# Attention: stack refills of two heads each, value fetches in seven parts

### What is the reference?

```python
q = split(x @ Wq); k = split(x @ Wk); v = split(x @ Wv)
scale = 1.0 / math.sqrt(HD)
scores_dot = jnp.einsum('bihd,bjhd->bhij', q, k) * scale
q_amp = _amp_norm(q); k_amp = _amp_norm(k)
q_phi = math.pi * jnp.tanh(split(x @ Wqp))
k_phi = math.pi * jnp.tanh(split(x @ Wkp))
q_cos = q_amp * jnp.cos(q_phi); q_sin = q_amp * jnp.sin(q_phi)
k_cos = k_amp * jnp.cos(k_phi); k_sin = k_amp * jnp.sin(k_phi)
scores_phase = (jnp.einsum('bihd,bjhd->bhij', q_cos, k_cos)
                + jnp.einsum('bihd,bjhd->bhij', q_sin, k_sin)) * scale
scores = scores_dot + lam * scores_phase
scores = jnp.where(causal[None, None], scores, -jnp.inf)
attn = jax.nn.softmax(scores, axis=-1)
out = jnp.einsum('bhij,bjhd->bihd', attn, v).reshape(b, s, d)
return out @ Wo
```

### What does the change do?

A half of a unit's stacks was refilled by four transfers of four heads each; it is now refilled by eight transfers of two heads each. A row that is contiguous on both sides was 4 x 512 x 4 bytes = 8 KB and is now 4 KB. A fetch of a batch's features was two transfers with rows of 6 KB and 8 KB; it is now seven with rows of 2 KB, three at the first place in SyncE's order and four at the second. The bytes, the places of the refills and fetches in SyncE's order and the waits before them are the same; the semaphore counts of those who wait follow the number of transfers.

```diff
--- before.py
+++ after.py
@@ -733,7 +733,7 @@
     PT = 10 * P
     LAST = NB - 1
     FULL = 7 * T
-    STACK, KEPT = 4 * 16, 2 * 16
+    STACK, KEPT = 8 * 16, 2 * 16
     FIRST = [0, 3, 4, 1, 5, 6, 7, 2]
     TURN_OF = {b: n for n, b in enumerate(FIRST)}
 
@@ -842,7 +842,7 @@
             return tile[:, 0:6, :].rearrange("p (s n) t -> p s n t", s=2)
 
         def wait_loaded(engine, b):
-            engine.wait_ge(loaded[b % 2], (b - 1) // 2 * 32)
+            engine.wait_ge(loaded[b % 2], (b - 1) // 2 * 7 * 16)
 
         block = ctx.enter_context(nc.Block())
 
@@ -859,9 +859,9 @@
                     for s in range(2):
                         sp.wait_ge(low_ready[s], 3 * (b - 1))
                     sp.wait_ge(v_ready, b - 1)
-                at = slice(0, 3 * T) if part == 0 else slice(3 * T, FULL)
-                sp.dma_start(value_flat[b % 2][:, at],
-                             value_kept[b][:, at]).then_inc(loaded[b % 2], 16)
+                for n in (range(0, 3) if part == 0 else range(3, 7)):
+                    at = slice(n * T, (n + 1) * T)
+                    sp.dma_start(value_flat[b % 2][:, at], value_kept[b][:, at]).then_inc(loaded[b % 2], 16)
 
             def keep(b, s, part):
                 if part == 0:
@@ -877,13 +877,16 @@
 
             def stack_heads(b, q, half):
 
-                at, heads = q * UH + 4 * half, slice(4 * half, 4 * half + 4)
-                queries, keys = (scratch[b][s].rearrange("n d h t -> (n d) h t")[:, at:at + 4, :] for s in range(2))
-                sp.dma_start(stack[0][q][0:2 * FR, heads, :].bitcast(F32), queries[0:2 * FR]).then_inc(stacked[q][half], 16)
-                sp.dma_start(stack[0][q][2 * FR:3 * FR, heads, :].bitcast(F32),
-                             queries[0:FR]).then_inc(stacked[q][half], 16)
-                sp.dma_start(stack[1][q][0:FR, heads, :].bitcast(F32), keys[0:FR]).then_inc(stacked[q][half], 16)
-                sp.dma_start(stack[1][q][FR:3 * FR, heads, :].bitcast(F32), keys[0:2 * FR]).then_inc(stacked[q][half], 16)
+                for h in range(4 * half, 4 * half + 4, 2):
+                    at, heads = q * UH + h, slice(h, h + 2)
+                    queries, keys = (scratch[b][s].rearrange("n d h t -> (n d) h t")[:, at:at + 2, :] for s in range(2))
+                    sp.dma_start(stack[0][q][0:2 * FR, heads, :].bitcast(F32),
+                                 queries[0:2 * FR]).then_inc(stacked[q][half], 16)
+                    sp.dma_start(stack[0][q][2 * FR:3 * FR, heads, :].bitcast(F32),
+                                 queries[0:FR]).then_inc(stacked[q][half], 16)
+                    sp.dma_start(stack[1][q][0:FR, heads, :].bitcast(F32), keys[0:FR]).then_inc(stacked[q][half], 16)
+                    sp.dma_start(stack[1][q][FR:3 * FR, heads, :].bitcast(F32),
+                                 keys[0:2 * FR]).then_inc(stacked[q][half], 16)
 
             def refill(b, q, half):
                 if (q, half) == (0, 0):
```

### What does the profiler show before the change?

The page is one execution under the profiler, slowest core; times in us unless marked ns, Lnnn a source line. Parts: engine busy times, 40 slices in busy tenths (PEclk is TensorE's granted clock), DMA queues, the critical chain, the costliest instruction groups (busy, mean ns, idle before and its releaser), DMA issues. The chain is left out here.

```text
span 1233.9 us, 16153 instructions
## 1 busy us (share of the span) xinstructions
PE 1088.7 (88%) x5200; PEld 649.5 (53%) x5200; DVE 912.2 (74%) x1927; ACT 657.0 (53%) x1205; POOL 270.4 (22%) x300
## 2 busy tenths in 40 slices
PE   4888888976999999778788898888999979999998
PEld 1223323324776767435455555555556636766775
DVE  3878998894887876777767775776776728787776
ACT  2244444425655555487647665665755646555554
POOL 2445565640000000102312221221222120000000
PEclk9789998987999999888779998998989989999999
DMA  5000000000323122338987787778577402422330
GB/s 199 0 1 1 0 0 1 0 1 29 109 92 116 70 69 70 65 140 238 293 199 172 188 189 186 175 176 204 134 176 189 78 1 70 138 78 95 115 100 26
DMA packets 47486, 129.04 MB, mean 105 GB/s; under 512 B 6960, under 2 KB 9008, under 8 KB 40880
## 3 DMA queue, kind: packets, MB, share of 16 engines
q1 hardware_dynamic: 45360, 127.54, 38.3%
q10 hardware_dynamic: 2048, 0.53, 0.2%
HBM read 88.72 MB, written 36.70 MB: 102 GB/s over the span
## 5 line engine op out<-in xcount | busy, mean ns | idle before, releaser
L1526 DVE TENSOR_REDUCE attn_maxima<-attn_ps_p 128x1 f32<-128x512 f32 (+3 forms) x235 | 146.0, 637 | 69.6 <-PE attn_ps_p L1011 60.8
L1937 ACT ACTIVATE moe_hidden<-moe_ps_h 128x512 f32<-128x512 f32 x128 | 76.4, 597 | 146.9 <-PE moe_ps_y L1875 142.3
L1444 POOL TENSOR_SCALAR_AFFINE_SELECT attn_probs<-attn_probs 128x512 f32<-128x512 f32 x128 | 84.9, 698 | 297.2 <-ACT attn_probs L1255 297.1
L2061 DVE TENSOR_TENSOR moe_gated<-moe_ps_y,moe_gate_all 128x512 f32<-128x512 f32 x106 | 73.2, 690 | 72.3 <-issue 44.2
L1006 PE MATMUL attn_ps_p<-attn_stack 96*128 96x384 f32 (+3 forms) x341 | 119.7, 394 | 6.6 <-DVE attn_maxima L1526 6.1
L1054 PE MATMUL attn_ps_q<-attn_stack 128*128 128x128 f32 (+3 forms) x343 | 109.5, 383 | 17.8 <-DMA attn_stack<-attn_neg_max 14.7
L1526 DVE TENSOR_REDUCE attn_maxima<-attn_ps_t 128x1 f32<-128x384 f32 (+3 forms) x117 | 74.5, 637 | 42.1 <-PE attn_ps_t L1011 35.0
L601 POOL TENSOR_TENSOR rwkv_rs<-rwkv_recept,rwkv_state 128x512 f32<-128x512 f32 x64 | 75.9, 1186 | 104.9 <-DVE rwkv_state L683 102.3
L683 DVE TENSOR_TENSOR_SCAN rwkv_state<-rwkv_decay,rwkv_kv 128x512 f32<-128x512 f32 x64 | 91.5, 1430 | 3.2
L2092 DVE TENSOR_TENSOR moe_hidden_low<-moe_hidden,moe_hidden_high 128x512 fp32r<-128x512 f32 x128 | 87.8, 686 | 7.3 <-ACT moe_hidden_high L1938 7.2
L1079 PE MATMUL attn_ps_o<-attn_probs,attn_v_ones 128*32 128x512 f32 (+3 forms) x1024 | 89.5, 470 | 2.4 <-POOL attn_probs L1444 2.4
(11 more groups left out here) (272 smaller groups left out, 2606.2 us busy)
## 6 DMA issues: line engine op xcount, KB each, us to landing
moe_gate_all<-moe_gates SPq DMA_DIRECT2D x128, 256.0 KB, 5.0
attn_kept<-parts SPq DMA_DIRECT2D x32, 768.0 KB, 5.8
attn_stack<-attn_kept SPq DMA_DIRECT2D x64, 384.0 KB
attn_stack<-attn_kept SPq DMA_DIRECT2D x64, 192.0 KB
value<-attn_values SPq DMA_DIRECT2D x5, 1024.0 KB, 6.0
value<-attn_values SPq DMA_DIRECT2D x5, 768.0 KB, 8.0
attn_values<-attn_early SPq DMA_DIRECT2D x2, 1792.0 KB, 11.4
attn_values<-attn_probs SPq DMA_DIRECT2D x2, 1792.0 KB, 16.2
```

What stands on the lines that cost most here:

```text
L1444: nc.gpsimd.affine_select(out=tile, in_=tile, compare_op=ALU.is_ge, fill=0.0, base=0, pattern=[[0, 4], [1, P]], channel_multiplier=-1).the ...
L1526: nc.vector.tensor_reduce(maxima[:, u % 2, h:h + heads, t], tiles, AX_X, ALU.max).then_inc(g_free, 1)
L1937: fn(hidden[:, s, 0:T], ps_h[s][0][:], ACT.Gelu)
```

### What were the times without the change?

| what | value |
|---|---|
| time, median of 3 runs (lowest to highest) | 1237.65 us (1236.73 to 1237.89) |
| the profiled execution's own time | 1235.65 us |
| its span in the profile | 1233.9 us |
| TensorE matmul, busy | 1088.7 us (88%) |
| TensorE weight load, busy | 649.5 us (53%) |
| VectorE, busy | 912.2 us (74%) |
| ScalarE, busy | 657.0 us (53%) |
| GpSimd, busy | 270.4 us (22%) |
| DMA packets | 47486, 129.04 MB |
| DMA queue of the large transfers (q1) | 45360 packets, 38.3% of 16 engines |
| mean granted clock of TensorE | 0.927 of full speed |

### Did it help?

The kernel now needs 1.4% less time.

| what | before | after |
|---|---|---|
| time, median of 4 runs on one chip (lowest to highest) | 1237.19 us (1236.13 to 1237.89) | 1212.47 us (1211.29 to 1221.64) |
| the profiled execution's own time | 1235.65 us | 1213.49 us |
| span in the profile | 1233.9 us | 1211.7 us |

The medians are 24.7 us apart. The ratio of the runs is 0.9859 with a 95% interval of 0.9817 to 0.9900, while the ratio of the two medians is 0.9800: three of the four runs after lie within 2.2 us of each other and the fourth took 1221.64 us. So the size of the gain is less sure than its direction, 1.0 to 2.0%.

What follows compares the result with a forecast made beforehand. The prediction took TensorE to set the pace, stopped by the small transfer of negated maxima. Of 21.2 us of waits it counted 12.7 us as removed and kept about 6 us after returns: 1231.5 us, range 1220 to 1243.

Steps and rivals of the forecast that it cites:

- The small transfer waits for the bulk packet under way, so half the packet length halves its delay: Negated maxima's 8 KB transfer: some 3.6 us probably spent behind bulk packets; packets half as long make it about 1.8 us.
- 60% of 21.2 us of waits, 12.7 us, fall away: Weight loads of L1054 waiting for the negated maxima, 14 waits in 300 us: 12.7 of 21.2 us counted as removed.
- some of it returns as waits for VectorE's maxima: Behind the removed waits of TensorE stand those for VectorE's maxima, so part of the 12.7 us returns; no separate size.
- The granted clock may sink as TensorE idles less: TensorE's granted clock of 0.91 to 0.94 may sink, returning part of the 12.7 us; no separate size.
- The fixed cost of a packet may weigh more, 1250 us: Refill traffic's share goes from 0.8 towards 0.9, small transfers land 0.4 us later: 12 us over 31 halves; slower: 0.19.
- Four more issues cost 1.6 us of SyncE's time per refill, and SyncE has slack: SyncE's refill issues: four added, near 0.4 us each, 1.6 us per refill, which SyncE's slack allows.
- 6 us of gain: Whole kernel: about 6 us kept of the 12.7 us counted as removed, after what returns.
- faster: Whole kernel faster by over 0.2%: chance 0.60, against 0.21 for within 0.2% and 0.19 for slower.

### Why was the prediction wrong?

Two terms are used here. A refill is what loads half a unit's stacks again, 1152 KB. The main part is the part of the attention from the first matmul of `weigh_values` to the last: 393.2 us long before and 370.3 us after.

**The main cause.** The change made each refill of the stacks shorter on the DMA engines: for the same 1152 KB the third refill of a batch, which has these engines nearly to itself, took 7.15 us in the median before and 6.55 us after, at the best 6.4 us. In this part TensorE stops about twice in every batch (16 times before) for a small transfer that is held up in that traffic, and its clock falls behind most of its longer stops. The shorter refills came with 4.7 us less idle time of TensorE and with 18.2 us less busy time of the same matmuls, since less of them ran at the lower clock. The kernel went from 1237.19 to 1212.47 us. With the refills changed alone it took 1214.64 us against 1232.82 us for the kernel before on that chip; with the fetches changed alone it took 1230.58 us, with no measured difference. With rows of 8 KB and a sixth of every refill left out, which also makes it shorter, it took 1205.49 us.

**The kernels in the order of their refills.** "Alone" is the length of the third refill of a batch from its first packet to its last, the median of batches 1 to 6; "waits" are TensorE's waits for a DMA in the main part of the attention; "half clock" is the time in that part at the lower of the two clock levels, 1.2 in place of 2.4 GHz.

| kernel | alone | main part | waits | half clock | time |
|---|---|---|---|---|---|
| 120 of 144 rows refilled, 8 KB | 5.50 us | 360.0 us | 8.7 us | 6.8 us | 1205.49 us |
| the changed kernel, 4 KB | 6.55 us | 370.3 us | 17.8 us | 13.7 us | 1212.47 us |
| refills changed alone, 4 KB | 6.41 us | 369.8 us | 12.7 us | 20.5 us | 1214.64 us |
| fetches changed alone, 8 KB | 7.18 us | 391.9 us | 20.7 us | 54.2 us | 1230.58 us |
| the kernel before, 8 KB | 7.15 us | 393.2 us | 21.1 us | 54.6 us | 1231.96 to 1237.19 us |
| 8 KB, eight transfers of at most 24 rows | 8.48 us | 402.7 us | 34.7 us | 65.3 us | 1247.13 us |
| 8 KB, eight transfers of 16 and 24 rows | 8.65 us | 429.1 us | 51.9 us | 92.2 us | 1277.29 us |
| 8 KB, small transfers sent elsewhere | 7.24 us | 379.0 us | 18.6 us | 41.0 us | 1223.68 us |

Each line but the times is one execution; the times are medians. Without the last row, all columns rise together, but for the two kernels with rows of 4 KB among themselves and 0.03 us between two refills. The last row stands apart: its refills are as long as before, and it removed a wait instead. The lightest refill says that the lever is the duration of the refill, since its rows stayed 8 KB. It also moves fewer bytes in one issue less, which this run doesn't separate from the duration; eight issues in place of four were slower in the two rows of 8.48 and 8.65 us.

**"The small transfer waits for the bulk packet under way, so half the packet length halves its delay": wrong.** The prediction took the negated maxima's small transfer as held up by one packet at a time, and expected 3.6 us of delay to become 1.8 us. The median landing went from 5.9 to 5.5 us only. A packet of 8 KB took 0.7 us in the median in the refill of batch 2 that runs alone, so one of them can't have been the delay of 3.6 us. The small transfer beside that refill ended where the refill ended: its last packet was over at 704.49 us and the refill's at 704.35 us before, 699.23 and 699.15 us after. When TensorE's direct wait for the landing was taken away, the kernel took 1223.68 us, only 0.9% less: TensorE then stopped 18.6 us for the refill's own landing. SyncE's queue still held the refills back until the small transfers had landed in that run, so it doesn't say what they cost in all.

**"60% of 21.2 us of waits, 12.7 us, fall away": too large.** In the main part TensorE's waits for these landings fell from 21.1 to 17.8 us, 3.3 us, and its idle time by 4.7 us (us, times, longest; before, then after):

```profile
PE attn_ps_q L1054 <- DMA attn_stack<-attn_neg_max: 11.6, 10, 2.3
PE attn_ps_v L1054 <- DMA attn_stack<-attn_neg_max: 9.5, 6, 3.2
```

```profile
PE attn_ps_q L1057 <- DMA attn_stack<-attn_neg_max: 12.0, 9, 3.6
...
PE attn_ps_v L1057 <- DMA attn_stack<-attn_neg_max: 5.8, 6, 2.0
```

A loop that runs faster asks for the same bytes sooner, and that probably uses up part of what was gained: the rate rose from 163 to 173 GB/s over the main part. That some of it returns as waits for VectorE's maxima was right: they went from 8.5 to 12.2 us.

**"The granted clock may sink as TensorE idles less": the wrong sign, and the term that decides.** The prediction subtracted for the clock. The clock rose from 0.93 to 0.98 in the main part. The time at the half clock fell by 54.6 - 13.7 = 40.9 us. TensorE was busy in 53.1 us of it before and in 13.7 us after. The 512-column matmuls of `attn_ps_o` took 1062 ns in these stretches and 593 ns outside them, in the median, 1.8 times as long; at that factor the difference of 39.4 us is worth an estimated 17.4 us, at a factor of 2 it would be 19.7 us. The busy times of the matmuls in the whole part, 350.80 us before and 332.59 us after, differ by 18.2 us. What precedes a fall can be read in the kernel before, in a stop of TensorE (the timeline's line of the matmul that ended it: start, length, instruction, in brackets the idle time before it) and in the stretches around it (busy time by stretch, the clock third from the end):

```profile
800.99 0.50 PE L1054 MATMUL attn_ps_q<-attn_stack 128*128 128x512 f32 x1 [2.30 <-DMA attn_stack<-attn_neg_max]
```

```profile
780.00:802.00 22.00, 18.17 (x141) 12.24 (x139) 16.59 (x29) 13.20 (x26) 5.24 (x8) 1.00 0.74 188
802.00:805.40 3.40, 3.40 (x17) 2.88 (x15) 2.15 (x4) 1.75 (x5) 0.00 (x0) 0.52 1.11 305
805.40:820.00 14.60, 12.68 (x98) 7.20 (x97) 10.72 (x19) 9.06 (x18) 2.84 (x4) 0.99 0.78 161
```

TensorE stopped for 2.3 us, started again at 800.99 us, and a microsecond later ran at the half clock for 3.4 us, busy without a gap. (The DMA share counts a packet whole where it starts, so that a short stretch can read above 1.) The kernel before has ten such periods in its main part, of 3.4 or 6.8 us, and the kernel after has four, of 3.4 us. Ahead of nine of the ten stood a stop of 0.8 to 3.2 us, or two. But seven other stops, of 0.8 to 1.4 us, had no fall behind them, so the length of a stop alone doesn't say whether the clock falls. The Trainium skill describes falls of this kind in "TensorE: Matmul & The Clock Gate", "HAM oscillation": waits for a DMA that come back in every step of a loop bring the clock down in every step. The trace agrees in part: most falls stood behind such waits, but not every wait had one. That the stops cause the falls is argued from their order in time and from the table above; the clock was not changed by itself.

**"The fixed cost of a packet may weigh more, 1250 us": did not happen.** Twice the packets gave a higher rate here, 193 in place of 168 GB/s in a refill that runs alone (one of batch 2; the DMA share was 0.91 and 0.90). The Trainium skill has a general rule the other way, in "DMA: Bandwidth & Descriptors", "Rules for kernel authors": many small transfers should be put together into a large one, since under 64 KB one pays mostly overhead. These transfers were larger than that, of 192 to 384 KB before and of 96 to 192 KB after, and the finer ones were faster. Where the rows stayed 8 KB and only the number of transfers was doubled, the times went the way of the rule: 1247.13 and 1277.29 us.

**"Four more issues cost 1.6 us of SyncE's time per refill, and SyncE has slack": right.** In the refill of batch 2 of the kernel after, the four added issues took 1.7 us (692.28 to 693.96 us), and SyncE's queue had waited 8.3 us just before that refill. The issues are not the gain either. Eight transfers with rows of 8 KB, as many as after the change, took 1247.13 us cut to at most 24 rows, and 1277.29 us with pieces of 16 and 24 rows.

**The forecast as a whole.** It kept 6 us of gain and 24.7 us were measured. It had the direction right and took "faster" as the likelier case, but by luck in part: the route it counted on, shorter waits for the small transfers, gave 3.3 of 24.7 us, and the larger term was forecast with the wrong sign. That the refill itself would be shorter was not among its terms.

**What stays open.** Why a KB takes 75 ns in a packet of 4 KB and 85 ns in one of 8 KB (the refill of batch 2) was not separated: the change also alters which heads are moved at the same time. Whether rows of 2 KB in the refills would be faster still was not tried. What the waits of SyncE's queue for the small transfers cost is open too.

### What carries over to other kernels?

Where a pipeline of transfers and an engine run almost in step, look at how long one bulk transfer takes from first to last packet, not only at the DMA share: 0.6 to 0.8 us of 7.2 us on a refill came with 18 to 25 us here, at the same share of 0.90. Price TensorE's waits together with the clock that follows them, from the busy time of the same matmuls in stretches at either level; here the clock gave back 18.2 us and the idle time 4.7 us. And when a wait is named in the profile, ask which wait stands right behind it on the same traffic, before counting on its full length: with 21 us of waits taken away, 18.6 us of others appeared.

### What did the runs show of the hardware that was not expected?

- The way in which 144 rows of 8 KB are cut into transfers changes the time of a refill that runs alone (median of six): 7.15 us in transfers of 48, 24, 24 and 48 rows, 8.65 us when the 48 are cut in 16, at the same DMA share of 0.90, and 8.48 us, with a DMA share of 0.77, when no transfer has more than 24 rows.
- Transfers of two heads with rows of 4 KB in place of four heads with 8 KB raised the rate of such a refill from 168 to 193 GB/s at the same DMA share, 0.90 and 0.91.
- A small transfer of 8 KB on another queue ended 0.1 us after the refill beside it in the third refill of batch 2, with rows of 8 KB (704.49 and 704.35 us) and of 4 KB (699.23 and 699.15 us) alike.
- Nine of ten stretches of 3.4 or 6.8 us at half the clock in the kernel before began in or behind stops of TensorE of 0.8 to 3.2 us, in a part where it is busy 89% of the time; seven stops of 0.8 to 1.4 us had none behind them.
